# AdaLN block with differential attention on 8 cores: order of the first phase and of the last tiles

**Profile.** How to read it: one execution, slowest core, us unless ns; L and a number is a source line. 1 busy time by engine, 2 the same in 40 slices (tenths; PEclk the granted TensorE clock), 3 DMA queues, 4 the chain that set the end, 5 groups by cost and what they waited for, 6 DMA issues and landing times.

```text
span 2414.7 us, 43928 instructions; the slowest of 8 cores (2406.6 to 2414.7 us)
## 1 busy us (share of the span) xinstructions
PE 2290.1 (95%) x17433; PEld 1315.4 (54%) x17764; DVE 584.1 (24%) x1112; ACT 1408.8 (58%) x1486; POOL 465.9 (19%) x461
## 2 busy tenths in 40 slices
PE   1799999999999999999999998999999999999999
PEld 1445666666666666666566664444444444444444
DVE  2742111111212111111346656520201011110101
ACT  1644999999898999999877775503030212212030
POOL 1330111111111111110145557520101010100100
PEclk9899999999999999999999999999999999999999
DMA  9704020122413112114334546841102010111101
GB/s 173 254 23 66 10 41 10 27 32 44 67 36 53 32 36 41 37 36 75 97 119 149 167 136 188 264 167 36 61 27 88 17 71 18 70 36 53 53 18 44
DMA packets 108023, 179.58 MB, mean 74 GB/s; under 512 B 37984, under 2 KB 70828, under 8 KB 106288
## 3 DMA queue, kind: packets, MB, share of 16 engines
q1 hardware_dynamic: 88976, 140.57, 18.5%
q0 software_dynamic: 18704, 35.65, 9.6%
q10 hardware_dynamic: 144, 0.52, 0.1%
HBM read 162.04 MB, written 67.12 MB: 95 GB/s over the span
## 4 chain that ended last, share of the span: by engine, by line
PE 90%; issue 3%; DMA 3%; DVE 2%; ACT 1%; POOL 1%; DVEq 0%; SPq 0%; ACTq 0%; POOLq 0%
PE bk L195 46%; PE sc L195 42%; DMA wm<-wmod 2%; PE bk L199 1%; PE sc L199 1%; ACT hT L202 0%; DMA aoR<-ao_scr 0%; DVE rec L624 0%; DVE ao_ch L206 0%; ACT expT L202 0%; DMA xo<-x 0%; POOL xo L206 0%; DVE Wo_sb L214 0%; DVE qS L210 0%; DVE bst L301 0%
## 5 line engine op out<-in xcount | busy, mean ns | idle before, releaser
L202 ACT ACTIVATE expT<-sc,Bneg 128x1024 bf16<-128x1024 f32 x1024 | 1107.6, 1115 | 148.1 <-PE sc L195 139.1
L195 PEld LDWEIGHTS bk<-v_aug,expT 128*128 128x128 bf16 x8192 | 542.9, 98 | 225.9 <-issue 9.5
L195 PE MATMUL bk<-v_aug,expT 128*128 128x129 bf16 x8192 | 638.8, 221 | 5.0 <-DVE ao_ch L206 3.4
L195 PE MATMUL sc<-qS,kS 128*128 128x512 bf16 x1831 | 562.4, 379 | 13.8 <-issue 2.9
L202 ACT ACTIVATE g<-sc,vecT 128x512 bf16<-128x512 f32 x256 | 175.9, 688 | 638.6 <-PE sc L195 628.2
L195 PE MATMUL sc<-h2F,w1q 128*128 128x512 bf16 x2001 | 448.1, 379 | 2.3
L195 PEld LDWEIGHTS sc<-h2F,w1q 128*128 128x128 bf16 x2048 | 199.5, 98 | 237.5
L195 PE MATMUL bk<-hT,Wre 128*128 128x512 bf16 x763 | 263.0, 379 | 4.5 <-DVE tg L218 2.8
L206 POOL TENSOR_TENSOR x1f<-x1f,gbb 128x1024 f32<-128x1024 f32 x32 | 75.5, 2363 | 713.5 <-DMA x1f<-x_scr 713.5
L195 PE MATMUL bk<-w2hi,g 128*128 128x512 bf16 x754 | 172.7, 379 | 0.8
L195 PE MATMUL bk<-w2lo,g 128*128 128x512 bf16 x753 | 172.7, 379 | 0.8
(11 more groups left out here) (136 smaller groups left out, 1453.6 us busy)
## 6 DMA issues: line engine op xcount, KB each, us to landing
xr<-x SPq DMA_DIRECT2D x32, 512.0 KB, 7.3
w_scr<-w POOLq DMA_DIRECT2D x32, 512.0 KB, 6.2
xo<-x SPq DMA_DIRECT2D x32, 512.0 KB, 6.2
x_scr<-xo SPq DMA_DIRECT2D x32, 512.0 KB, 4.8
x1f<-x_scr SPq DMA_DIRECT2D x32, 512.0 KB, 4.4
out<-x1f SPq DMA_DIRECT2D x32, 512.0 KB, 2.9
wms<-wmod POOLq DMA_DIRECT2D x8, 1024.0 KB, 11.2
ao_scr<-ao_ch SPq DMA_DIRECT2D x32, 256.0 KB, 2.5
```

The source lines that it names most:

```text
L195: return p.op("tensor", lambda e: e.matmul(out, lhsT, rhs, start=start, stop=stop, skip_group_check=True), waits, sig)
L202: return p.op("scalar", lambda e: e.activation(out, in_, fn, bias=bias, scale=scale), waits, sig)
```

**Old kernel.**

- time, median of 2 runs: 2425.24 us (2415.67 and 2434.82)
- the profiled execution: time, span: 2416.27 us, 2414.7 us
- span of all cores: 2406.6 to 2414.7 us
- busy PE, ACT, DVE, POOL: 95%, 58%, 24%, 19%
- mean granted TensorE clock of all cores: 0.994 to 0.996
- chain that ended last: PE 90%, issue 3%, DMA 3%, DVE 2%

**Computes.**

```python
mod = (silu(c) @ wmod).reshape(8, 6, 1, -1)        # per batch element
sa, ca, ga, sb, cb, gb = (mod[:, i] for i in range(6))
ga = (2 * (ga >= 0) - 1) * maximum(abs(ga), 0.25)  # gb likewise
h = layernorm(x) * (1 + ca) + sa                   # x: 8 x 4096 x 1024, f32
q, k, v = h @ Wq + bq, h @ Wk + bk, h @ Wv + bv    # 8 heads of 128
attn = softmax(q k^T / sqrt(128))
out1, out2 = attn @ v1, attn @ v2                  # v1: heads 0-3 twice, v2: heads 4-7 twice
ao = out1 - lam * out2                             # lam from the four lambda vectors
ao = 0.2 * (layernorm(ao) * ln_w + ln_b)
x = x + ga * (ao @ Wo + bo)
h = layernorm(x) * (1 + cb) + sb
x = x + gb * (gelu(h @ w1 + b1) @ w2 + b2)         # 4096 hidden
```

**Change tried.** In the first phase: the small vectors load through ScalarE's DMA queue in place of SyncE's; the Wk and Wq columns of head 0 alone go ahead of the last wmod block, those of head 1 behind it; the broadcast of bv waits for that block. All four parts of Wv load right behind the x rows of chunk 1. The copies of the transposed tiles alternate between DVE and ACT by bank, and each K or Q product waits for the pair of tiles that it reads. V of chunk c - 1 runs between the norm and the transposes of chunk c + 1; statistics of chunk c + 1 are issued ahead of K and Q of chunk c, and their ACT part sits between the K and the Q of head 1. In the gate code one operation reads SBUF in place of PSUM. In the output tiles the load of attention rows goes ahead of a store, and, where the copy is ACT's (the tiles behind attention), the transpose and copy of the next tile go ahead of the second norm.

```diff
@@ -233,23 +233,29 @@
     wm1v = wm1[:, :].rearrange("p (k n) -> p k n", k=KT)
     k_wm1 = []
     Wkqd = [d[:, :].rearrange("(k p) n -> p k n", p=128) for d in (Wk_d, Wq_d)]
+
+    def load_w01(h, waits=()):
+        for i in range(2):
+            k_wa[h] = p.dma("gpsimd", W01[i][:, :].rearrange("p (k n) -> p k n", k=KT)
+                            [:, :, h * 128:(h + 1) * 128],
+                            Wkqd[i][:, :, h * 128:(h + 1) * 128], "wa%d" % h, waits)
+
+    k_wa = {}
     for j in range(4):
         if j == 3:
-            for i in range(2):
-                k_wa = p.dma("gpsimd", W01[i][:, :].rearrange("p (k n) -> p k n", k=KT),
-                             Wkqd[i][:, :, 0:256], "wa")
+            load_w01(0)
         k_wm1.append(p.dma(
             "gpsimd", wm1v[:, :, j * 512:(j + 1) * 512],
             wmod_d[:, j * 512:(j + 1) * 512].rearrange("(k p) n -> p k n", p=128),
             "wm%d" % j))
+    load_w01(1)
 
     for off, n, d in ((C_C, 8, c_d), (C_BQ, 8, bq_d), (C_BK, 8, bk_d), (C_LNW, 8, lnw_d),
                       (C_LNB, 8, lnb_d), (C_B1, 32, b1_d)):
-        p.dma("sync", rows[off:off + n, :], d[:].rearrange("(k p) -> k p", p=128), "vec")
+        p.dma("scalar", rows[off:off + n, :], d[:].rearrange("(k p) -> k p", p=128), "vec")
     for i, d in enumerate((lq1_d, lk1_d, lq2_d, lk2_d)):
-        p.dma("sync", rows[C_L + i:C_L + i + 1, :], d[None, :], "vec")
+        p.dma("scalar", rows[C_L + i:C_L + i + 1, :], d[None, :], "vec")
     k_rows = p.last("vec")
-    k_bv = p.dma("scalar", bvbc[:, :], bv_d[:].partition_broadcast(128), "bv")
 
     x_tok = {}
     norm_tok = {}
@@ -281,8 +287,7 @@
     k = tt(lam4[:, 4:5], lam4[:, 2:3], lam4[:, 3:4], ALU.subtract, [k])
     k_lam = ts(lamneg[:, :], lam4[:, 4:5], LAMBDA_INIT, -1.0, ALU.add, ALU.mult, [k])
     free[7] = k_lam
-    k_bveff = stt(bveff[:, :], bvbc[:, CW:H], lamneg[:, 0:1], bvbc[:, 0:CW],
-                  ALU.mult, ALU.add, [k_lam, k_bv])
+    k_bv = p.dma("scalar", bvbc[:, :], bv_d[:].partition_broadcast(128), "bv", [k_wm1[3]])
 
     for j in range(16):
         for kt in range(KT):
@@ -318,11 +323,12 @@
 
     T_pe = {}
 
-    def norm1(c):
+    def norm1(c, nd=2):
+
         k5, k6 = stat_tok[c]
         for i in range(4):
             t = 4 * c + i
-            if i < 2:
+            if i < nd:
                 norm_tok[t] = ts(h_bf[i][:, :], xr[t % 8][:, :], mvA[c % 2][:, 2 * i:2 * i + 1],
                                  rsA[c % 2][:, i:i + 1], ALU.subtract, ALU.mult,
                                  [k5, T_pe.get(c - 1)])
@@ -333,7 +339,7 @@
 
     hT_tok = {}
     k_mod1 = [None]
-    TB = (2, 3, 0, 1)
+    TB = (0, 1, 2, 3)
 
     def transpose1(c):
         for kp in range(4):
@@ -350,37 +356,40 @@
                 kt = 2 * kp + k2
                 dst = hT[:, kt * S + c * CW:kt * S + (c + 1) * CW]
                 src = bank_bf(b)[:, k2 * 512:(k2 + 1) * 512]
-                if b == 2:
+                if b % 2 == 0:
                     f = ts(dst, src, caT[:, kt:kt + 1], saT[:, kt:kt + 1], ALU.mult, ALU.add,
                            [k, k_mod1[0]])
                 else:
                     f = act(dst, src, AF.Identity, [k, k_mod1[0]],
                             bias=saT[:, kt:kt + 1], scale=caT[:, kt:kt + 1])
-            free[b] = f
-            hT_tok[(c, b != 2)] = f
+            free[b] = hT_tok[(c, kp)] = f
 
     v_tok = {}
     k_wvc = {}
+    k_bveff = [None]
 
     def wv_combine(q):
+        if q == 0:
+            k_bveff[0] = stt(bveff[:, :], bvbc[:, CW:H], lamneg[:, 0:1], bvbc[:, 0:CW],
+                             ALU.mult, ALU.add, [k_lam, k_bv])
         for kt in (2 * q, 2 * q + 1):
             k_wvc[0] = stt(Wvc[:, kt * CW:(kt + 1) * CW], wvv[:, kt, CW:H], lamneg[:, 0:1],
                            wvv[:, kt, 0:CW], ALU.mult, ALU.add, [p.last("wv%d" % q), k_lam])
 
-    def vproj(c):
-        for i in range(4):
+    def vproj(c, tiles=range(4)):
+        for i in tiles:
             t = 4 * c + i
             b = 2 + i % 2
             for kt in range(KT):
                 k = mm(bank(b), hT[:, kt * S + t * 128:kt * S + (t + 1) * 128],
                        Wvc[:, kt * CW:(kt + 1) * CW], kt == 0, kt == KT - 1,
-                       [free[b], hT_tok[(c, 0)], hT_tok[(c, 1)], k_wvc[0]] if kt == 0 else (),
+                       [free[b], hT_tok[(c, 2)], hT_tok[(c, 3)], k_wvc[0]] if kt == 0 else (),
                        sig=kt == KT - 1)
             free[b] = tt(v_aug[:, t * 516:(t + 1) * 516]
                          .rearrange("p (j c) -> p j c", j=4)[:, :, 0:128],
                          bank(b).rearrange("p (j c) -> p j c", j=4),
                          bveff[:, :].rearrange("p (j c) -> p j c", j=4), ALU.add,
-                         [k, k_bveff])
+                         [k, k_bveff[0]])
             v_tok[t] = free[b]
 
     def proj_mm(b, w, h, c, kt, waits=()):
@@ -394,13 +403,13 @@
     sq_free = [None] * 4
     sq_tok = [None] * 4
 
-    def qkproj(c, h):
+    def qkproj(c, h, mid=None):
         n = 2 * h
         for w, (dst, col) in enumerate(((kS[h], C_BK), (qS[h], C_BQ))):
             b = 4 + n % 2
             for kt in range(KT):
-                k = proj_mm(b, w, h, c, kt, [free[b], k_wa, hT_tok[(c, 0)], hT_tok[(c, 1)]]
-                            if kt == 0 else ())
+                k = proj_mm(b, w, h, c, kt, [free[b] if kt == 0 else None, k_wa[h],
+                                             hT_tok[(c, kt // 2)]])
             src = dst[:, c * CW:(c + 1) * CW]
             free[b] = act(src, bank(b), AF.Identity,
                           [k, k_wm1_used], bias=vecT[:, col + h:col + h + 1])
@@ -408,6 +417,8 @@
             sq_tok[n] = tt(sqA[n][:, :], src, src, ALU.mult, [free[b], sq_free[n]],
                            eng="gpsimd")
             n += 1
+            if w == 0 and mid is not None:
+                rstd1(mid)
 
     def norm_mm(b, sq, n, waits):
 
@@ -451,52 +462,62 @@
 
     wvv = wv_st[:, :].rearrange("p (k n) -> p k n", k=KT)
     Wvd = Wv_d[:, :].rearrange("(k p) n -> p k n", p=128)
-    LAG = 4
     x_load(1)
+    for q in range(4):
+        wv_load(q)
     stats1(0, range(4))
     rstd1(0)
     norm1(0)
     cp(saT[:, :], bank(6)[:, 0:8], [k_wm1_used])
     k_mod1[0] = free[6] = ts(caT[:, :], bank(6)[:, 8:16], 1.0, None, ALU.add)
     transpose1(0)
+    x_load(2)
     stats1(1, range(4))
-    rstd1(1)
-    for c in range(NC):
+    qkproj(0, 0)
+    qkproj(0, 1, mid=1)
+    norm1(1, 3)
+    transpose1(1)
+    for q in range(4):
+        wv_combine(q)
+    norms1(0)
+    x_load(3)
+    qkproj(1, 0)
+    qkproj(1, 1)
+    stats1(2, range(2))
+    vproj(0, [0, 1])
+    stats1(2, range(2, 4))
+    rstd1(2)
+    norm1(2)
+    vproj(0, [2, 3])
+    transpose1(2)
+    for c in range(2, NC - 1):
         if c + 2 < NC:
             x_load(c + 2)
-            if c < 4:
-                wv_load(c)
-        if c >= 1:
-            norms1(c - 1)
+        norms1(c - 1)
+        stats1(c + 1, range(4))
         qkproj(c, 0)
-        if c + 1 < NC:
-            norm1(c + 1)
-        if 1 <= c <= 4:
-            wv_combine(c - 1)
-        qkproj(c, 1)
-        if c + 2 < NC:
-            stats1(c + 2, range(2))
-        if c + 1 < NC:
-            transpose1(c + 1)
-        if c >= LAG:
-            vproj(c - LAG)
-        if c + 2 < NC:
-            stats1(c + 2, range(2, 4))
-            rstd1(c + 2)
+        qkproj(c, 1, mid=c + 1)
+        norm1(c + 1)
+        vproj(c - 1)
+        transpose1(c + 1)
+    norms1(NC - 2)
+    qkproj(NC - 1, 0)
+    qkproj(NC - 1, 1)
+    vproj(NC - 2, [0, 1])
     k_ones = memset(v_aug[:, :].rearrange("p (t c) -> p t c", c=129)[:, :, 128:129], 1.0,
                     [k_wvc[0]], sig=True)
     for i in range(2):
         k_wb = p.dma("gpsimd", Wre[i][:, :].rearrange("p (k n) -> p k n", k=KT),
                      Wkqd[i][:, :, 256:H], "wb", [norm_tok[4 * NC - 1], norm_tok[4 * NC - 3]])
     norms1(NC - 1)
-    vproj(NC - LAG)
+    vproj(NC - 2, [2])
     for h in range(2):
         bound_a(h, 6 + h)
-    vproj(NC - LAG + 1)
+    vproj(NC - 2, [3])
+    vproj(NC - 1, [0])
     for h in range(2):
         bound_b(h, 6 + h)
-    for c in range(NC - LAG + 2, NC):
-        vproj(c)
+    vproj(NC - 1, [1, 2, 3])
 
 
     sqn_tok = {}
@@ -684,8 +705,8 @@
         if j < 7:
             mod2_load(j + 1)
         old = g_tok.get(j - 1)
-        k0 = ts(tg[0][:, :], bank(b), 0.0, 2.0, ALU.is_ge, ALU.mult, [k, old])
-        k1 = free[b] = cp(tg[1][:, :], bank(b))
+        k1 = free[b] = cp(tg[1][:, :], bank(b), [k, old])
+        k0 = ts(tg[0][:, :], tg[1][:, :], 0.0, 2.0, ALU.is_ge, ALU.mult, [k1])
         k2 = stt(tg[2][:, :], tg[1][:, :], -1.0, tg[1][:, :], ALU.mult, ALU.max, [k1])
         k3 = ts(tg[2][:, :], tg[2][:, :], 0.25, None, ALU.max, waits=[k2])
         k4 = stt(tg[0][:, :], tg[0][:, :], -1.0, tg[2][:, :], ALU.add, ALU.mult, [k0, k3])
@@ -885,22 +906,25 @@
```

(9 more changed lines are left out.)

**Estimate beforehand.** TensorE, busy 95% of the span, was taken to bound the kernel. The terms 2 + 9 + 4 + 4 = 19 us off the profiled 2416 us gave 2397 us, stated as 2400 us, 8 in 10 from 2384 to 2418 us.

**Outcome.** Run time stayed within half a per cent, down by 0.43%.

The changed kernel takes 2407.21 us (median of 29 runs), the kernel before 2416.63 us (28 runs). The ratio is 0.9957, 95% interval [0.9948, 0.9966]: 10.4 us less, by 2416.6 x 0.0043 (9.4 us by the two medians). Eight executions of each kernel took longer, from 2484 to 2815 us (in those of the changed kernel the cores of one die had a lower granted clock); the medians count them and the ratio leaves them out. The profiled execution took 2406.74 us with a span of 2405.2 us; the cores end between 2394.9 and 2405.2 us, further apart than before (2406.6 to 2414.7 us).

What follows compares the result with a forecast made beforehand.

Steps and rivals of the forecast that it cites:

- the earlier wmod block: At the start: fewer Wk and Wq bytes and no bv broadcast ahead of the last wmod block; 2 us back.
- 9 us of idle TensorE: First phase, 60 to 120 us: halved copies, products starting on their own tiles and V as cover recover some 9 us.
- 4 us of clock: First phase, 60 to 120 us: of 6.8 us lost to a lowered granted clock, some 4 us come back.
- 4 us in the last tiles: Last tiles: TensorE waits 4.9 us for aoT; with the copy ahead of the second norm, 4 us come back.
- within 2%: Whole kernel: time changes by no more than 2% either way, given a chance of 0.97.
- the V products themselves are only moved: First phase: V goes between the norm and the transposes; the products are only moved, with no gain or loss counted.
- The loop: 13 us forecast: Chunk loop of the first phase: some 9 us of idle TensorE and 4 us of clock expected back.
- not 1.5 us: First phase: a residue of about 1.5 us per chunk stays, as the last ACT copies end behind the transposes.
- one without cover: First phase: chunk 1 has no cover in the new order either; no size of its own.
- The clock's 4 us: First phase, 60 to 120 us: some 4 us of the 6.8 us lost to a lowered clock expected back.
- packets set the pace of the split columns: At the start: shorter W rows keep as many packets, so 2 us back, not the 4 us that bytes suggest.
- The way to slower: First phase: DVE holds back eight chunks by 3 us each, early Wv delays x rows; about 2430 us; over 2% slower: 0.01.

**Why the prediction was right in direction and too large in size.**

**What was forecast and measured.** The forecast was 2400 us, 8 in 10 from 2384 to 2418 us, by a sum of 19 us less: 2 us from the earlier wmod block, 9 us of idle TensorE and 4 us of clock in the first phase, 4 us in the last tiles. Measured were 2407.2 us, ratio 0.9957 [0.9948, 0.9966], 10.4 us less. The range and "within 2%" held. Of the 15 us that the sum put ahead of attention 13.6 us had come by the first exponential and 9.1 us were left at the first attention product.

**The step that failed: "the V products themselves are only moved".** It counted V as neutral. In the kernel before, the V products of five of the eight chunks ran as one dense stretch behind the last K and Q products, and the load of Wre, the K and Q weights of heads 2 to 7, was issued at the stretch's beginning, at 175.8 us, for a first use at 214.5 us. With V in the loop only those of two chunks are left there. The load itself takes 23 us; from its issue to its first use there were 38.7 us before, and 18.2 us now. It was issued at 182.6 us, behind the last chunk's squares on GpSimd, and the last of it landed at 206.7 us; TensorE had reached its first use at 200.8 us and stood for 5.9 us (1.3 to 5.9 us from core to core), and its next products ran at a granted clock of 0.50, 631 ns for 379 ns. That is the main cause of the missing part of the gain: 4.5 of the missing 8.6 us at the median core, and more on the cores that waited longest and ended last. Issuing the load ahead of those squares, with nothing else changed, removed the wait on every core and the gap (3.2 us between exponential and product, as before, for 10.7 us). The kernel then took 2401.7 us, ratio 0.9924 [0.9911, 0.9938]. Side by side with the changed kernel on one further chip it was 2421.5 us against 2423.9 us, ratios 0.9917 and 0.9931, intervals touching. On that chip the cores at full clock ended 5.4 us earlier with the load issued early (2396.2 us for 2401.6 us by the median), and those held at 0.81 in the first phase, which set the time there, 2.0 us earlier. So the mechanism is shown, and its worth at full clock is some 5 us; the 8 us between the two ratios of different chips are more than that, and the rest stays open. That the kernel with the early load comes within a microsecond of the forecast 19 us is in part luck, since the terms of the sum were off both ways.

**The loop: 13 us forecast, 10.8 us measured.** With the start of the kernel put back as it was, and the Wre load issued early, the first exponential came at 201.9 us for 212.6 us before, by the medians of one execution each. The steady chunks behaved better than forecast: TensorE waits 0.3 us per chunk for copies, not 1.5 us, and runs 19.5 of 20 us. But chunk 1 waits for its x rows, which now share the DMA engines with all four Wv loads, and chunk 2 for its norm. In the trace the eight Wv combinations, 5.4 us of VectorE, stand together ahead of chunk 2's statistics; that they are the cause was not tested. The waits for normalised rows are 4.0 us in each of these two chunks and 2.5 us in chunk 0. Chunk 1 had been named as one without cover, and that was right. The clock's 4 us did not come. From 60 to 120 us TensorE of the kernel before had four gaps of some 3 us, each followed by 4 to 6 us with the granted clock down to 0.50; the changed kernel has two such places, with the clock lowered for some 8 us each. Both lose 6.8 us. A third one came where attention begins, and loses another 3.4 us.

**The start: 2 us forecast, 5.9 us at the block, 0 to 4 us at the end.** The last wmod block landed at 42.8 us for 48.7 us. Two things swallowed most of it. The bv broadcast, whose issue waits for that block, stands in ScalarE's program and held it for 27.3 us ahead of chunk 0's norm; with the start changed alone in the old loop the block came 3 us earlier, the first K product 0.6 us later, and the kernel took as long as before, ratio 1.0007 [0.9996, 1.0018]. And chunk 1 hangs on its x rows: with the broadcast moved off ScalarE's queue the first K product came at 48.0 us for 51.2 us, and chunk 1's at 65.3 us, no earlier than the 65.2 to 68.1 us of four executions without that move (medians of the cores). Put back as it was in the new loop, the start cost nothing that can be measured: 0.9938 [0.9924, 0.9952] against 0.9924 [0.9911, 0.9938], both with the Wre load issued early. That packets set the pace of the split columns was right (0.9 us for half of the bytes); the rest of the 5.9 us comes from the broadcast and the small vectors, or from something that the new loop adds, since in the old loop all of it together brought 3 us; which wasn't found.

**The last tiles: 4 us forecast, 3 to 4 us measured.** With the copy ahead of the second norm, and the load of attention rows ahead of a store, the 4.9 us wait for aoT was gone on all cores. The stretch from the last attention product to the end went from 952.9 to 949.2 us. Alone, this part gave a ratio of 1.0001 [0.9977, 1.0025], with one execution of 2437.0 us in it in which two cores had a lowered clock; the six at full clock had a median of 2416.0 us for 2419.0 us before. Waits for attention rows read back from DRAM, 2.4 to 7.5 us in all, stand in its place, and on cores with the longest ones nothing is gained.

**The way to slower did not come.** VectorE was busy 13 to 16 of 20 us from 60 to 160 us, and TensorE's waits behind it are in the first three chunks alone, 10.4 us with ScalarE's share of the norm, not 3 us in each of eight.

**What to carry to other kernels.**

Before work is moved out of a dense stretch, list what is loading under it: issue, landing and first use of each transfer, not TensorE's waits alone, since a load that is covered shows no wait. A DMA issue that waits for something late belongs on a queue whose engine has nothing to do until then, and not behind big loads there, or it is late itself; moved off ScalarE but behind 4 MB of weights it cost some 8 us, and no run here put it ahead of them. An early gain at one stage is worth what the next stage's own inputs let through; find the next landing before adding it to the sum.

**What the runs showed of the hardware.**

On one chip, cores were held at a granted clock of 0.81 through the first phase, for five stretches of 20 us on end, with TensorE busy for all 20 us of each, and came back to 1.00 some 40 us into attention. That is neither the full 2.4 GHz nor the half clock of 1.2 GHz. The level was the same 0.81 in windows of 2 us, so it is no mean of the two. In one execution it was two cores of a die (4 and 5: ends at 2415.2 and 2418.1 us) while the other six were at 1.00 from 100 to 180 us and ended between 2396.9 and 2402.0 us; in another all eight (0.86 to 0.89 over the first 220 us). The kernel before takes 2441.5 us on this chip and 2416.6 to 2419.9 us on others, and the change's ratio is 0.9931 there. In all 19 executions of three kernels on this chip the cores with a lowered clock were whole pairs of neighbours, 0 and 1, 2 and 3, 4 and 5, 6 and 7, from one pair to all four, and other pairs from one execution to the next. The Trainium skill, TensorE: Matmul & The Clock Gate, Part 1, names such a third level, 13/16 of the clock or 1.95 GHz, and has it for a whole die at a time; the level agrees with the 0.81, the whole die does not, by cores 4 and 5 against 6 and 7. Neither the levels nor their lengths followed anything that the change did: the kernel before had them too, and a core at 0.81 even hid the change's flaw, the exposed load.
